# A row convolution on single rows of m, with the interpolation weights applied on ScalarE and VectorE

### What is the reference?

```python
aW, dW = _dwt_last(x)
_, u_LH = _dwt_axis(aW, -2)
u_HL, _ = _dwt_axis(dW, -2)
gm = jnp.sqrt(u_LH ** 2 + u_HL ** 2 + 1e-08)
g = 1.0 / (1.0 + gm ** 2 / _K ** 2)
u_k = x + up(g * u_LH) + up(g * u_HL)      # up: linear resize to 512x512
y = jnp.einsum('bchw,oc->bohw', u_k, conv_w) + conv_b[None, :, None, None]
t = jnp.moveaxis(y, 1, -1)
t = (t - mean(t)) / jnp.sqrt(var(t) + _LN_EPS) * ln_w + ln_b
return jnp.moveaxis(jax.nn.relu(t), -1, 1)
```

### What was edited?

`m_rows` is held once, split in even and odd rows, and `x_rows` uses one of its two halves; both are loaded one step ahead. The product (`mix_m`) takes single m rows, 64 deep, against the plain centred weights; each row is convolved once for its use as the lower and once as the upper neighbour (20 matmuls of 64x64 and 64 columns instead of 10 of 128x64 and 128 columns). ScalarE multiplies the one set of results by its row factor into `q_sb` (two instructions, one for each output row), VectorE multiplies the other by its factor and adds. `mix_m` of the next two tiles stands between `conv_x` and `up`. The first rsqrt is split in two calls, and VectorE's work is ordered by two tiles.

```diff
+                f[pair % 2, :, pair // 2, :, g] = -a, -b
...
-        m_rows = sb("m_rows", [P, 2, B, RG, L])
-        w_rows = sb("w_rows", [P, 2, WCOLS, C])
+        m_rows = sb("m_rows", [P, B, 3, L])
+        row_w = sb("row_w", [P, 2, GPS // B, 2, 2])
...
-            def load_x(step, u, t):
+            def load_x(step, t):
 
                 b, r = t // RG, t % RG
                 pair = RG * step + r
                 low = tile_row(pair) if isinstance(step, int) else first_row(pair)
-                if not (isinstance(step, int) and step < 2):
-                    sp.wait_ge(y_done, TPS * step - 2 * TPS + t + 1)
-                sp.dma_start(x_rows[r % 2 * C:(r % 2 + 1) * C, u, b, r // 2],
-                             x[b, :, bass.ds(low, 2), :]).then_inc(xr_landed[u][b], 16)
-            def load_m(step, u, b):
-                if not (isinstance(step, int) and step < 2):
-                    sp.wait_ge(q_done[1], TPS // 2 * step - TPS + RG // 2 * b + RG // 2)
-                for s in range(2):
-                    src = m_dram[b * C:(b + 1) * C, bass.ds(RG * step + s, RG), :]
-                    sp.dma_start(m_rows[s * C:(s + 1) * C, u, b], src).then_inc(mr_landed[u][b], 16)
+                if not (isinstance(step, int) and step == 0):
+                    sp.wait_ge(y_done, TPS * step - TPS + t + 1)
+                sp.dma_start(x_rows[r % 2 * C:(r % 2 + 1) * C, 0, b, r // 2],
+                             x[b, :, bass.ds(low, 2), :]).then_inc(xr_landed[b][r // 2], 16)
+            def load_m(step, b):
+                if not (isinstance(step, int) and step == 0):
+                    sp.wait_ge(mixed, GPS * step - GPS + GPS // B * (b + 1))
+                of_batch = m_dram[b * C:(b + 1) * C]
+                for odd in range(2):
+                    n = 2 if odd else 3
+                    src = of_batch[:, bass.ds(RG * step + odd, n, step=2), :]
+                    sp.dma_start(m_rows[odd * C:(odd + 1) * C, b, 0:n], src).then_inc(mr_landed[b], 16)
...
-            def conv_m(p, k):
-                p, k = p + k // (2 * TPS), k % (2 * TPS)
-                u, b, r = k // TPS, k % TPS // RG, k % RG
+            def mix_m(n, k):
+                n, k = n + k // TPS, k % TPS
+                b, r = k // RG, k % RG
                 if r == 0:
-                    pe.wait_ge(mr_landed[u][b], 2 * 16 * p + 2 * 16)
-                if k % TPS == 0:
-                    pe.wait_ge(wr_done, 2 * p + u + 1)
-                for h in range(2):
-                    if not (isinstance(p, int) and p == 0 and k < 4):
-                        pe.wait_ge(y_copied, 2 * TPS * p + k - 3 + h)
-                    for s in range(*QSEGS[h]):
-                        low = SEGLOW[s]
-                        for t in range(2):
-                            last = nc.tensor.matmul(q_bank(k, h)[MB * t:MB * t + MB, s - QSEGS[h][0], :],
-                                                    m_rows[:, u, b, r + t, low:low + MB],
-                                                    w_rows[:, u, 2 * (r + t):2 * (r + t) + 2, :].rearrange("p g c -> p (g c)"),
-                                                    start=True, stop=True)
...
+            def mix_m(n, k):
+                n, k = n + k // TPS, k % TPS
+                b, r = k // RG, k % RG
                 if r == 0:
+                    pe.wait_ge(mr_landed[b], 32 * n + 32)
+                if not (isinstance(n, int) and n == 0 and k < 4):
+                    pe.wait_ge(y_copied, TPS * n + k - 3)
+                if not (isinstance(n, int) and n == 0 and k == 0):
+                    pe.wait_ge(q_made, 2 * GPS * n + k)
...
+                for s, low in enumerate(SEGLOW):
+                    for t, odd, slot, dst in ((0, 0, r // 2, mixed_low(k)), (1, 1, r // 2, mixed_low(k)),
+                                              (0, 1, r // 2, mixed_high), (1, 0, r // 2 + 1, mixed_high)):
+                        last = nc.tensor.matmul(dst[MB * t:MB * t + MB, s, :],
+                                                m_rows[odd * C:(odd + 1) * C, b, slot, low:low + MB],
+                                                w_cent[odd * C:(odd + 1) * C, :],
+                                                start=True, stop=True, skip_group_check=True)
+                last.then_inc(mixed, 1)
...
+            def conv_x(n, k):
+                b, r = k // RG, k % RG
+                pe.wait_ge(xr_landed[b][r // 2], 32 * n + 32)
+                pe.wait_ge(low_scaled, 2 * GPS * n + k + 2)
+                if not (isinstance(n, int) and n == 0 and k < 4):
+                    pe.wait_ge(y_copied, TPS * n + k - 2)
...
+            def step(n, last=False):
+                for k in range(0, TPS, 2):
+                    conv_x(n, k)
+                    if not (last and k == TPS - 2):
+                        mix_m(n, k + 2)
+                    up(n, k)
...
-            def copy_q(p, k):
-                act.wait_ge(q_done[0], TPS * p + k // 2 + 1)
+            def scale_low(p, k):
+                if k % TPS == 0:
+                    act.wait_ge(wr_done, 2 * p + k // TPS + 1)
+                act.wait_ge(mixed, TPS * p + k // 2 + 1)
                 if not (isinstance(p, int) and p == 0 and k < 4):
                     act.wait_ge(y_done, 2 * TPS * p + k - 2)
-                nc.scalar.copy(q_sb[:, k // 2 % 2, QSEGS[0][0]:QSEGS[0][1]], q_bank(k, 0)).then_inc(q_copied[0], 1)
+                w = row_w[:, k // TPS % 2, k % RG // 2, 0]
+                for g in range(2):
+                    nc.scalar.mul(q_row(k, g), mixed_low(k), w[:, g:g + 1]).then_inc(low_scaled, 1)
...
-            def row_weights_of(p, u, first=False):
-                if not first:
-                    dve.wait_ge(q_done[1], TPS * p + TPS // 2 * u - TPS // 2)
-                f = rows_f[:, bass.ds((2 * p + u) * WCOLS, WCOLS)]
-                nc.vector.tensor_tensor(w_rows[:, u], f.unsqueeze(2).to_broadcast([P, WCOLS, C]),
-                                        w_cent[:].unsqueeze(1).to_broadcast([P, WCOLS, C]),
-                                        ALU.mult).then_inc(wr_done, 1)
+            def row_weights_of(p, u):
+                nc.vector.tensor_copy(row_w[:, u].rearrange("p r j g -> p (r j g)"),
+                                      rows_f[:, bass.ds((2 * p + u) * WCOLS, WCOLS)]).then_inc(wr_done, 1)
...
+            def add_high(p, k):
+                w = row_w[:, k // TPS % 2, k % RG // 2, 1]
+                for g in range(2):
+                    dve.wait_ge(mixed, TPS * p + k // 2 + 1)
+                    dve.wait_ge(low_scaled, 2 * TPS * p + k + g + 1)
+                    nc.vector.scalar_tensor_tensor(q_row(k, g), mixed_high, w[:, g:g + 1], q_row(k, g),
+                                                   ALU.mult, ALU.add).then_inc(q_made, 1)
...
+                        add_high(p, k + 2)
+                    for back, t in behind:
+                        normalise(back, t)
```

More of the change, by code:

```diff
@@ L46 @@
 SEGLOW = [0, 51, 103, 155, L - MB]
-QSEGS = [(0, 3), (3, 5)]
+NSEG = len(SEG)
 PAIRS = L + 1
@@ L55 @@
 TPS = B * RG
+GPS = TPS // 2
 STEPS = PAIRS // RG
 TRIPS = STEPS // 2
-WCOLS = 2 * RG
+WCOLS = 4 * RG // 2
 CHUNKS = 2
@@ L269, in build @@
         m_done = sem("m_done")
-        xr_landed = [[sem(f"xr_landed{i}{b}") for b in range(B)] for i in range(2)]
-        mr_landed = [[sem(f"mr_landed{i}{b}") for b in range(B)] for i in range(2)]
+        xr_landed = [[sem(f"xr_landed{b}{i}") for i in range(RG // 2)] for b in range(B)]
+        mr_landed = [sem(f"mr_landed{b}") for b in range(B)]
         z_stored = [[[sem(f"z_stored{g}{b}{i}") for i in range(2)] for b in range(B)] for g in range(2)]
         wr_done = sem("wr_done")
-        q_done = [sem(f"q_done{h}") for h in range(2)]
-        q_copied = [sem(f"q_copied{h}") for h in range(2)]
+        mixed = sem("mixed")
+        low_scaled = sem("low_scaled")
+        q_made = sem("q_made")
         y_done = sem("y_done")
@@ L410, in _ @@
                 sp.wait_ge(m_stored[u], 16 * (C // 2))
-            for u in range(2):
-                load_m(u, u, 0)
+            load_m(0, 0)
             for i in range(NIMG - M_LAG, NIMG - 3):
@@ L416, in _, with step @@
             for t in range(TPS):
-                load_x(0, 0, t)
-            for i in range(NIMG - 3, NIMG - 1):
+                load_x(0, t)
+            for i in range(NIMG - 3, NIMG):
                 store_m(i, i % 2)
[L420 to L423, removed]
             for u in range(2):
                 sp.wait_ge(m_stored[u], 16 * (NIMG // 2))
-            for u in range(2):
-                load_m(u, u, 1)
-            def step(n, u):
+            load_m(0, 1)
+            def step(n):
                 for t in range(TPS):
                     if t % RG == 0:
[L433 to L440, removed]
+                        load_m(n, t // RG)
+                    load_x(n, t)
+            for n in range(1, 4):
+                step(n)
+            with sp.Fori(4, STEPS - 1) as n:
+                step(n)
```

(129 more changed lines are left out.)

33 lines of the change are left out of this document (10 added, 23 removed).

### What does the profiler show before the change?

How to read it: one execution, slowest core, us unless ns; L and a number is a source line. 1 busy time by engine, 2 the same in 40 slices (tenths; PEclk the granted TensorE clock), 3 DMA queues, 4 the chain that set the end, 5 groups by cost and what they waited for, 6 DMA issues and landing times.

```text
span 1858.4 us, 131567 instructions
## 1 busy us (share of the span) xinstructions
PE 1744.8 (94%) x53696; PEld 1325.4 (71%) x53696; DVE 1386.4 (75%) x2790; ACT 1403.8 (76%) x2355; POOL 573.0 (31%) x1054
## 2 busy tenths in 40 slices
PE   6899999999999859999999999999999999999994
PEld 6798999999999846666666666666666666666662
DVE  2688888888888536777777777777777777777774
ACT  3799999999999547777777777777777776777774
POOL 0000000000000012454554544545445445455455
PEclk9899999999999779999999999999999999999996
DMA  5699999999999478999999999999999999999984
GB/s 183 224 287 297 290 291 285 287 293 292 287 287 289 137 188 241 297 294 301 298 295 299 300 292 301 298 298 299 293 302 299 293 298 300 291 301 299 300 239 128
DMA packets 285520, 514.45 MB, mean 277 GB/s; under 512 B 36520, under 2 KB 200744, under 8 KB 285480
## 3 DMA queue, kind: packets, MB, share of 16 engines
q1 hardware_dynamic: 235272, 377.40, 69.2%
q0 software_dynamic: 50208, 136.52, 21.9%
HBM read 343.11 MB, written 170.66 MB: 276 GB/s over the span
## 4 chain that ended last, share of the span: by engine, by line
PE 36%; DMA 30%; issue 14%; DVE 10%; ACT 4%; POOL 2%; SPq 2%; POOLq 1%; DVEq 1%; ACTq 0%
DMA out_dram<-z 21%; PE banks L515 13%; DMA y<-in_x_dram 9%; PE banks L526 8%; DVE z L1068 5%; PE banks L665 3%; PE banks L644 3%; DVE z L1014 3%; PE banks L675 3%; PE banks L690 3%; ACT y L848 2%; POOL out_dram L465 2%; PE banks L708 2%; ACT y_sq L844 1%; DVE var L1027 1%
## 5 line engine op out<-in xcount | busy, mean ns | idle before, releaser
L465 POOL DMA_DIRECT2D out_dram<-z x1038 | 566.8, 547 | 607.0 <-DVE z L1014 292.8
L515 PE MATMUL banks<-bands,y 64*64 64x70 f32 x16384 | 476.7, 223 | 47.9 <-DMA y<-in_x_dram 26.3
L515 PEld LDWEIGHTS banks<-bands,y 64*64 64x64 f32 x16384 | 452.9, 134 | 60.2 <-issue 59.6
L526 PE MATMUL banks<-sums,x_rows 64*64 64x70 f32 x16384 | 487.2, 224 | 8.0 <-issue 7.3
L526 PEld LDWEIGHTS banks<-sums,x_rows 64*64 64x64 f32 x16384 | 459.4, 133 | 12.0 <-issue 7.8
L1068 DVE TENSOR_TENSOR z<-banks,y 128x512 f32<-128x512 f32 x520 | 357.2, 688 | 141.2 <-ACT y L848 79.5
L848 ACT ACTIVATE y<-banks,b_scaled,lnw_col 128x512 f32<-128x512 f32 x520 | 407.4, 784 | 0.0
L675 PEld LDWEIGHTS banks<-up_w,q_sb 64*64 64x64 f32 x10400 | 267.9, 133 | 143.0 <-issue 143.0
L838 ACT COPY q_sb<-banks 128x384 f32<-128x384 f32 x260 | 124.4, 478 | 320.8 <-PE banks L644 320.8
L844 ACT ACTIVATE y_sq<-banks,b_cent 128x512 f32<-128x512 f32 x520 | 359.4, 691 | 1.4 <-PE banks L675 0.6
L644 PE MATMUL banks<-w_rows,m_rows 128*64 128x128 f32 x5200 | 342.6, 278 | 18.1 <-DVE w_rows L1007 18.1
(11 more groups left out here) (40 smaller groups left out, 1286.9 us busy)
## 6 DMA issues: line engine op xcount, KB each, us to landing
x_rows<-in_x_dram SPq DMA_DIRECT2D x520, 256.0 KB, 6.0
out_dram<-z POOLq DMA_DIRECT2D x1038, 128.0 KB, 5.7
y<-in_x_dram SPq DMA_DIRECT2D x256, 512.0 KB, 5.1
m_rows<-m_scratch SPq DMA_DIRECT2D x260, 259.0 KB, 4.7
m_scratch<-m_out SPq DMA_DIRECT2D x128, 259.0 KB, 4.9
x_rows<-in_x_dram SPq DMA_DIRECT2D x8, 192.0 KB
sums<-in_bands_dram SPq DMA_DIRECT2D x1, 536.0 KB, 9.1
x_rows<-in_spread_dram SPq DMA_DIRECT2D x1, 512.0 KB
```

What stands on the lines that cost most here:

```text
L465: pool.dma_start(out[b, :, bass.ds(low + g, 1), :].rearrange("c h w -> c (h w)"), z[g * C:(g + 1) * C, u if r >= 0 else 1 - u, t, :]).then ...
L515: last = nc.tensor.matmul(h_bank(q)[HB * c:HB * c + HB, :, HB * k + at:HB * k + at + n], x_in[rows, s, k, P * q + HB * c:P * q + HB * c + HB],
L526: last = nc.tensor.matmul(w_bank(v)[HB * c:HB * c + HB, :, HB * (k // 2) + at:HB * (k // 2) + at + QW], hfilt[rows, s % 2, q, 1 - f, P * b ...
```

### What were the times without the change?

| | |
|---|---|
| median of 3 runs | 1855.92 us (1844.03 to 1862.32) |
| the profiled execution: its time, its span | 1860.11 us, 1858.4 us |
| PE, PEld busy | 1744.8 us (94%), 1325.4 us (71%) |
| DVE, ACT, POOL busy | 1386.4 us (75%), 1403.8 us (76%), 573.0 us (31%) |
| DMA moved | 514.45 MB, mean 277 GB/s |
| granted TensorE clock, mean | 0.974 |

### What was expected?

TensorE was taken to set the second stage's pace, transfers just behind; three limits at 3.8 to 3.95 us plus friction gave 4.10 us a pair. 260 x 0.30 = 78 us off 1856 gave 1778 us, between 1720 and 1850.

### Faster or slower?

Faster: a run takes 6.4% less time than it did.

The changed kernel takes 1736.05 us (median of 4 runs, 1734.03 to 1739.56) against 1857.37 us (median of 4 runs, 1844.03 to 1862.32): the ratio is 0.9359 with a 95% interval of 0.9308 to 0.9411, so 6.4% faster. The profiled execution took 1737.12 us, with a span of 1735.4 us.

What follows compares the result with a forecast made beforehand.

Steps and rivals of the forecast that it cites:

- The main cause: Second stage, TensorE: the product of m falls from 1.31 us a pair of tiles to about 0.72.
- The freed time: TensorE, second stage: the shorter product frees 0.59 us a pair, which alone gives 3.8 us a pair.
- limit at 3.94 us: Second-stage transfers: 4.40 us x share 0.97 x 0.924 for 7.6% fewer bytes, so 3.94 us a pair.
- The friction: Second stage: an allowance above the three limits of 3.8 to 3.95 us, putting a pair at 4.10 us.
- ScalarE and VectorE: Second-stage work a pair: ScalarE 3.55 us with two multiplies for one copy, VectorE 3.88 us with two adds gained.
- The way to the other side: Second stage: ScalarE and VectorE deliver q late, TensorE waits every pair, 4.5 us a pair, 1880 us; slower had chance 0.10.
- the sum: Second stage: 260 pairs x 0.30 us = 78 us off 1856, giving 1778 us.

Runs made afterwards that it cites:

- the bytes alone: The kernel before, with each image's load of m cut from 8 rows to 5 per channel from the third step on, so products use stale rows: 1853.64 us, ratio 0.9982.

### Why was the prediction right in direction, and too small in size?

The time lay in the forecast range (1720 to 1850 us), but the gain was 121 us where 78 had been summed.

**The main cause was foreseen.** The change is 6.4% faster because the product of m holds TensorE 0.59 us of a pair of tiles instead of 1.24. This is shown, not argued: with the new product issued twice, so that it held TensorE 1.16 us, the time went from 1736 back to 1837 us, with all the rest of the change kept. Without the shorter product the rest of the change is thus worth at most some 20 us. Whether the product would bring as much without the rest was not tested.

**The freed time was set too small.** The forecast priced the new product at 0.72 us from the first stage's average of 18.1 ns for an instruction of this shape, and the freed time at 0.59 us. The first stage's instructions have 70 columns and not 64; by the second stage's price for a column that alone turns 14.7 ns into 16.1, by estimate. And busy time covers gaps between starts that are shorter than one instruction's 220 ns; that this is the rest of the 18.1 is not shown. In the second stage 40 instructions took 0.59 us, 14.7 ns each, and an undisturbed pair fell from 4.35 to 3.68 us, by 0.67: 0.08 us a pair more than forecast, 21 us in 260 pairs. What was priced was a busy time; what counts is the distance from one group's start to the next one's. The Trainium skill, "TensorE: Matmul & The Clock Gate", section "The mechanism" in the part on packing small matmuls, has tiles in different positions of the array run at the same time. The trace is in keeping with it: one of these instructions lasts 219 ns, and 40 of them follow each other in 590. How much of that overlap comes from the positions and how much from the pipelining of any matmuls it does not tell.

**The transfers set no limit at 3.94 us.** The prediction turned the DMA share of 0.97 into 3.94 us of transfers for a pair, and that step failed. That a pair then took 3.96 us is a coincidence. With three superfluous rows of m loaded, so that a pair carries the old bytes, the changed kernel took 1742.6 us and the DMA engines moved 327 GB/s at a share of 1.02, where before it was 298 at 0.97; with the saved rows left out of the kernel before, the time did not change (ratio 0.9982) although the share fell to 0.90. A share of 0.97 thus left room for a tenth more bytes a second, though at 327 GB/s TensorE began to wait for loads, 6.7 us in 400. The Trainium skill, "Perfetto Trace Analysis", section "Identifying the Most-Contended Engine", says that occupancy misleads for the 16 DMA engines, which these two runs bear out. The same section prefers the busy share of weight loads to that of matmuls for judging how close TensorE is to its roofline. That is another question than which engine sets the pace, and for the latter the trace has matmul time tell more: weight loads, as the union of their times, were busy 257 of 400 us before and 254 after, while matmuls went from 396 (TensorE set every pair) to 381 (it waited once in four).

**The friction was real, smaller, and in one place.** The forecast put a pair at 4.10 us and named no place for the surplus over 3.8. Measured were 3.96 us on average, and this term alone is 260 x 0.14 = 36 of the 43 us by which the forecast fell short. An undisturbed pair took 3.68 us; each step of four pairs has 1.0 to 1.2 us more, of which 0.62 are one wait of TensorE for `r_parts`, the parts of the reciprocal deviation. Before `r_parts` is ready VectorE first normalises two tiles, which themselves wait for TensorE's spread; that takes 3.50 us from spread to spread, and TensorE has only 2.87 us of work between. From average to average it is 260 x (4.40 - 3.96) = 114 us, and from its first x product to the end the second stage took 113 us less. The other 8 of the 121 us lie ahead of its first x product or in the spread between executions. That more work on TensorE shifts this wait is seen in two runs: with one of the product's five segments repeated the wait shrank from 0.63 to 0.46 us and the time grew by only 5.5 us, where 39 were expected; with the product repeated in full it vanished. Two clips of VectorE moved behind `r_parts` took only 0.1 us off it. That this chain is the limit of the fourth pair is read from the trace; no run took it away.

**ScalarE and VectorE.** ScalarE was put at 3.55 us a pair and measured at 3.59 (362.54 / 101). One multiply takes 0.54 us and not the estimated 0.43; two back to back take 0.95, not much over the 0.86 put down for them. VectorE was put at 3.88 and measured at 3.56: the new adds take 1.00 us for two instead of 1.16, and the normalisations, which now stand in twos, 1.29 us instead of 2 x 0.69. The way to the other side, TensorE waiting between the x product and the upsampling in every pair, did not come: where the trace was read, the new product started 0.90 us behind the x product and the upsampling 0.59 us behind that. The place in the order helps a little: with the product behind the upsampling the time was 1745 us instead of 1736.

**Not in the sum.** In the profiled executions the second stage also began 10 us earlier. Some 6 of these come from TensorE reaching the last products of the first stage earlier, which differs between executions (below). 2.7 are the change's own: the first product of m, which stood behind the last results of the first stage, is now done ahead of them, so that the first x product starts 1.6 us behind the start of VectorE's last instruction of the first stage instead of 4.3.

### What carries over to other kernels?

Price a TensorE group by the distance between the starts of neighbouring groups in the stretch where it will stand, not by busy time or by another stage's average. A DMA share near 1 names a suspect only; loading the bytes again for nothing, or leaving them out, tells in one run each whether they matter. And when one engine's part gets shorter, look for the chain that goes out to another engine and comes back within the same interval: it did not shrink with it, and it takes its share of the gain.

### What was not expected of the hardware?

The tail of the first stage, 64 products of 96 rows ahead of the second stage, ran at either level of TensorE's clock in different executions. The kernel before, profiled execution (start:end and us, then busy us of PE, PEld, DVE, ACT, POOL, granted clock, DMA share, GB/s):

```profile
615.00:620.00 5.00, 4.04 (x231) 3.81 (x228) 3.55 (x8) 3.95 (x7) 0.00 (x0) 1.00 1.03 239
620.00:625.00 5.00, 1.38 (x85) 1.24 (x79) 3.86 (x8) 2.67 (x5) 0.00 (x0) 1.00 0.51 151
625.00:630.00 5.00, 5.00 (x145) 4.99 (x140) 1.50 (x3) 2.93 (x5) 0.00 (x0) 0.63 0.08 26
630.00:637.00 7.00, 7.00 (x73) 6.86 (x66) 1.22 (x4) 2.27 (x4) 0.00 (x0) 0.50 0.13 41
637.00:646.00 9.00, 9.00 (x44) 9.00 (x44) 2.26 (x5) 0.96 (x2) 0.00 (x0) 0.50 0.01 2
```

and the changed kernel with its product of m behind the upsampling, whose first stage has the same instructions on TensorE:

```profile
620.00:625.00 5.00, 4.29 (x111) 4.07 (x108) 2.73 (x6) 3.03 (x5) 0.00 (x0) 1.00 0.19 60
625.00:630.00 5.00, 5.00 (x47) 5.00 (x47) 1.43 (x3) 1.44 (x3) 0.00 (x0) 1.00 0.01 4
630.00:637.00 7.00, 7.00 (x63) 7.00 (x63) 3.81 (x9) 4.77 (x7) 0.00 (x0) 1.00 0.70 169
```

In the first, TensorE was busy 1.38 of 5 us from 620 us and the granted clock then fell from 1.00 to 0.50, 2.4 to 1.2 GHz; in the second it was busy 4.29 of 5 and the clock stayed. At the lower level the 64 products took 13.97 us. In the changed kernel's profiled execution they ran at the lower level too, but began 6 us earlier (626.6 against 632.6 us), and the clock came back sooner. The busy time just before does not sort the executions: from 620 to 625 us TensorE was busy 3.72 of 5 us in the kernel with the clips held back, where the clock fell, and 3.24 of 5 in the one with a segment twice, where it stayed at 1.00. What decides is not shown by these runs. Between executions the first x product of the second stage thus stood anywhere from 656.84 to 676.94 us. Most of such a difference of up to 20 us is no effect of an edit to the second stage, so the experiments are also to be compared from that first product on: 1181.5 us before, 1068.5 with the change, 1073.2 with the bytes put back, 1181.1 with the bytes alone, 1081.8 with one segment twice, 1083.7 with the product behind the upsampling, 1067.3 with the clips held back and 1173.6 with the product twice. By this measure the place of the product is worth 15 us and the repeated segment costs 13, each from one execution. But the first twenty pairs of the stage differ as well: 77.3 us with the change, 85.0 with the product behind the upsampling and 87.2 with the repeated segment, where single pairs of 6.9 and 7.4 us hold idle time that the profile gives no releaser for. Over the 200 pairs from the 41st on a pair takes 3.96, 4.02 and 3.98 us, so the repeated segment costs some 3 us of 260 pairs and the place some 14.
